# A four-layer transformer kernel: layer 3 pipelined over its groups, and layer 0's side work placed earlier

## The chip, the cores and the metric

The program runs on one core of a Trainium2 chip, in float32, in one launch. The metric is the device time of the launch in microseconds (us). A core has TensorE (PE, with its weight loads shown apart as PEld), VectorE (DVE), ScalarE (ACT), GpSimd (POOL) and SyncE (SP), each with a queue of its own that it works off in order; semaphores tie them together.

## What is computed

Four layers, each an attention and a feed-forward part, and a layer norm after each residual sum. The input is 16 sequences of 256 tokens, 128 features wide. Shortened to the layers that the change touches:

```python
x = _layernorm(x + L0_attn(x))      # 16 heads of 64, causal, bias by distance
x = _layernorm(x + L0_ffn(x))       # one of 8 experts per token, 512 slots each
...                                  # layers 1 and 2
x = _layernorm(x + L3_attn(x))      # 16 heads, q and k to unit length, q times exp(scale), bias b_out
x = _layernorm(x + L3_ffn(x))

def L3_ffn(xf):                     # 4 experts, the best 2 per token
    topk_scores, topk_idx = top_k(xf @ gate_W + gate_b, 2)
    weights = softmax(topk_scores)
    def expert(w1, b1, g1, be1, w2, b2, g2, be2):
        h = relu(layernorm(xf @ w1 + b1, g1, be1))
        return layernorm(h @ w2 + b2, g2, be2)
    return sum(weights * expert_outputs[topk_idx]) + xf
```

## The kernel before

The tokens are worked on in `GROUPS` = 8 groups of two sequences, 512 tokens, which lie as `NT` = 4 tiles of 128 tokens by 128 features. `x_all` holds the tokens of all groups in SBUF through the whole program. `x_tok` is the group now worked on, `xT` the same turned, features by tokens, and `r_tok` takes the residual sum. The eight PSUM banks are written out by number. There is no scheduler: the order on every engine is the order in which the instructions are written, and a `Block` gives each engine its own piece, with a meeting of the engines at its end. A loop body ends with `end_of_body`, in which POOL clears the body's semaphores.

`attention` (L416) serves layers 0, 1 and 3. It goes over 16 pairs of heads and sequences (`n_it`), i = 0 to 15, plus some steps to empty the pipe. In a step PE makes the scores of pair i in two of banks 0 to 3 (L492), multiplies values of pair i-4 in bank 6 (L530) and turns probabilities of pair i-3 in banks 4 and 5 (L509). DVE takes the row maximum (`row_max`: L604 and L611 in layer 3, L598 in layer 0), the reciprocal of the sums of pair i-1 (L617), then copies the values' result (L622) and half of the turned probabilities (L628). ACT does four exponentials (L718) and the other half of the turned ones (L739). POOL multiplies the probabilities of pair i-1 by the reciprocals (L682 in layer 3, L677 and L679 in layer 0), two operations of it per step in layer 3. The scores of pair i wait for the exponentials of pair i-2, since they share banks. At the end PE multiplies by the output weights (L546) and DVE adds the residual (L632).

Layers 0 and 1 pass a `side` to it, a set of functions that is called in each step on every engine and puts other work there: on DVE between the reciprocal and the copies, on PE between values and turning. Layer 0's is `norm_and_route0` (L1129), which normalises the group before (root by `rsqrt`, L285 to L292, eight small dependent operations), finds each token's expert, counts slots, and writes the tokens out by POOL. Its projections come as `items`, 2 ahead of step 0 and the others during the first steps by the list `during`.

Layer 3 has no side work. Each of its groups is one body of a loop, in a row:

```python
with nc.Fori(0, GROUPS) as g:
    take_x("l3x", g)                       # L398 copy, L404 turn, L410 copy
    l3_attention()                         # L2338 projections, L2392 turning, then attention
    post_norm("l3n")                       # L343 statistics, rsqrt, L354 scaling, L371 turning
    l3_experts()
    post_norm("l3m", last=True, group=g)   # the same, and the store of the result by SP
    end_of_body()
```

`l3_experts` makes the gate scores (L2431) and the up projections of the four experts (L2437), picks the best two on DVE (L1414 to L1438), adds the bias and takes statistics of each expert (L2509, L2513, L2516), and its root. ACT then normalises (L2471); PE turns (L2450), ACT applies relu (L2479), PE multiplies down (L2437 again), and the same bias, statistics and root follow for the outputs, whose weighted sum goes into `r_tok` (L2536, L2543, L2544).

## Time and profile before

| | us |
|---|---|
| median of three runs | 4243.66 |
| the runs | 4234.35 to 4249.37 |
| profiled execution | 4230.03 |
| its span, first to last instruction | 4228.2 |

| engine | busy us | share of the span |
|---|---|---|
| PE | 3168.5 | 75% |
| DVE | 2652.1 | 63% |
| PEld | 2015.7 | 48% |
| ACT | 1891.4 | 45% |
| POOL | 1046.1 | 25% |

The shares are means over stages that differ. A stage is read by the engine that works without a pause in it and by what ends the pauses of the others. In the rows further down, the bracket at the end of a row is the idle time of that engine just before the row, with the instruction that ended it.

### The profile page before, as it was taken

Reading aid. Unit: us, or ns where it says so; the run is one execution under the profiler, and the core shown is the slowest. Engines: PE = TensorE matmul, PEld = TensorE weight load, DVE = VectorE, ACT = ScalarE, POOL = GpSimd, SP = SyncE. Lnnn points to the kernel's source line nnn. Section 1 sums busy time; section 2 is a strip of 40 time slices with the busy share of each in tenths; the row PEclk is TensorE's granted clock in tenths of the full one; section 3 lists DMA queues with packets and bytes.
Section 4 is the critical chain, followed back from the end, with each engine's and each line's share of the span. In section 5 each row is a group of like instructions: output and inputs, shape, how many; then the busy total and the mean of one; then the engine's idle time right before and its main releaser. Section 6 shows DMA issues by size and latency. Waiting matters only on the chain. (4 is left out here: it accounts for less than half of the span.)

```text
span 4228.2 us, 66824 instructions
## 1 busy us (share of the span) xinstructions
PE 3168.5 (75%) x22126; PEld 2015.7 (48%) x22126; DVE 2652.1 (63%) x8334; ACT 1891.4 (45%) x5236; POOL 1046.1 (25%) x1285
## 2 busy tenths in 40 slices
PE   5987888557888888888577877778766766756756
PEld 3554445334555555455344444445444444444444
DVE  3665666216666566674566666666767667667667
ACT  1554455214545345453333444433635635645645
POOL 0443344104444334450000000000203303303303
PEclk9999999779999999998788888888878878878878
DMA  2000000220000000000100000000000000000000
GB/s 96 1 6 3 3 3 3 83 74 3 4 1 4 4 4 4 1 4 1 39 1 1 0 0 0 0 0 1 1 4 1 4 4 1 4 4 1 4 4 4
DMA packets 21395, 39.96 MB, mean 9 GB/s; under 512 B 2172, under 2 KB 16541, under 8 KB 19928
## 3 DMA queue, kind: packets, MB, share of 16 engines
q1 hardware_dynamic: 18792, 31.82, 2.2%
q0 software_dynamic: 2304, 4.37, 0.4%
q8 instruction: 161, 2.64, 0.3%
q14 instruction: 138, 1.13, 0.1%
HBM read 27.86 MB, written 8.68 MB: 9 GB/s over the span
## 5 line engine op out<-in xcount | busy, mean ns | idle before, releaser
L682 POOL TENSOR_TENSOR prob<-prob,rsum 128x512 f32<-128x512 f32 x512 | 521.8, 1040 | 827.4 <-DVE rsum L617 826.3
L530 PE MATMUL banks<-probT,bigC 128*64 128x256 f32 (+1 forms) x3072 | 397.0, 379 | 150.6 <-DVE probT L628 79.6
L492 PE MATMUL banks<-bigB,bigA 64*128 64x256 f32 (+1 forms) x3072 | 418.9, 394 | 78.5 <-ACT prob L718 32.4
L604 DVE TENSOR_REDUCE nmax<-banks 128x4 f32<-128x1024 f32 x256 | 313.2, 1224 | 126.4 <-PE banks L492 126.0
L530 PEld LDWEIGHTS banks<-probT,bigC 128*64 128x64 f32 x3072 | 199.5, 138 | 335.4 <-ACT probT L739 194.3
L492 PEld LDWEIGHTS banks<-bigB,bigA 64*128 64x128 f32 x3072 | 259.4, 197 | 205.0 <-issue 67.1
L718 ACT ACTIVATE prob<-banks,nmax,tiny 128x256 f32<-128x256 f32 x512 | 284.3, 566 | 70.0 <-DVE nmax L611 66.6
L739 ACT ACTIVATE probT<-banks 128x512 f32<-128x512 f32 (+1 forms) x384 | 213.9, 557 | 188.1 <-PE banks L509 187.8
L718 ACT ACTIVATE prob<-banks,nmax 128x256 f32<-128x256 f32 x512 | 237.9, 477 | 123.7 <-DVE nmax L604 123.6
L628 DVE COPY probT<-banks 128x512 f32<-128x512 f32 (+1 forms) x384 | 246.5, 642 | 48.7 <-PE banks L509 42.8
L677 POOL TENSOR_TENSOR prob<-prob,rsum 128x256 f32<-128x256 f32 x256 | 156.6, 612 | 453.6 <-DVE rsum L617 452.7
L509 PEld LDWEIGHTS banks<-w_const,prob 64*128 64x128 f32 x5632 | 212.5, 142 | 117.2 <-issue 95.2
L509 PE MATMUL banks<-w_const,prob 64*128 64x64 f32 x5632 | 262.8, 233 | 0.9
L622 DVE COPY bigA<-banks 128x256 f32<-128x256 f32 x384 | 158.2, 412 | 133.2 <-PE banks L530 127.7
L718 ACT ACTIVATE prob<-prob,nmax 128x128 f32<-128x128 f32 (+1 forms) x512 | 225.9, 445 | 21.4 <-DVE nmax L598 21.4
L480 PE MATMUL banks<-xT,home_l 128*128 128x512 f32 x320 | 172.6, 666 | 50.1 <-issue 22.1
L2338 PE MATMUL banks<-home_l0a,xT 128*128 128x512 f32 x384 | 183.4, 641 | 7.9 <-PEq L395 7.9
L2083 DVE TENSOR_TENSOR bigD<-bigD,w_const 128x1024 f32<-128x1024 f32 x128 | 149.5, 1219 | 49.4 <-ACT bigD L1987 49.4
L587 DVE SCALAR_TENSOR_TENSOR bigD<-banks,w_const 128x512 f32<-128x512 f32 x160 | 108.9, 687 | 100.3 <-PE banks L480 100.3
L598 DVE CUSTOM_DVE_ANT_0 prob<-banks,bias_t 128x128 f32<-128x128 f32 (+1 forms) x512 | 152.1, 353 | 28.6 <-PE banks L492 27.3
L404 PE MATMUL banks<-w_const,x_tok 128*128 128x128 f32 x64 | 16.9, 416 | 195.5 <-DVE x_tok L398 195.5
L1910 PE MATMUL banks<-bigC,bigB 32*128 32x512 f32 (+1 forms) x768 | 157.1, 599 | 0.2
(495 smaller groups left out, 6575.8 us busy)
## 6 DMA issues: line engine op xcount, KB each, us to landing
home_l<-in_l1f SPq DMA_DIRECT2D x1, 2321.5 KB, 13.1
bigA<-in_l0f SPq DMA_DIRECT2D x4, 578.0 KB, 3.8
bigB<-in_l0f SPq DMA_DIRECT2D x4, 578.0 KB, 5.7
home_l<-in_l2f SPq DMA_DIRECT2D x1, 2312.0 KB, 10.3
home_l0a<-in_l3a SPq DMA_DIRECT2D x1, 2120.0 KB, 9.0
home_l0a<-in_l0a SPq DMA_DIRECT2D x1, 2048.0 KB, 10.5
slots<-prob SPq DMA_DIRECT2D x2, 1024.0 KB, 6.7
bigC<-rpe_rows SPq DMA_DIRECT2D x1, 2048.0 KB, 7.9
```

The costliest lines, as they stand in the source:

```text
L480: last = nc.tensor.matmul(bank[item_bank[n]][:, col:col + wide], l, r, start=True, stop=True)
L492: mm = nc.tensor.matmul(bank[2 * (i % 2) + e][:, qc * S:qc * S + keys[qc]], bigA[half(e), c, b * S + qc * P:b * S + qc * P + P], keys_of(c ...
L509: tr = nc.tensor.transpose(bank[4 + r][:, at(e, m):at(e, m) + HD], prob[half(r), i % 4, e, qc, kc * P:(kc + 1) * P], ident[half(r), half(r)])
L530: mm = nc.tensor.matmul(bank[6][half(e), q0:S], bigC[:, b * SC + kc, v_col(2 * c + e):v_col(2 * c + e) + HD], probT[:, i % 2, e, kc * S:kc ...
L604: reduced = dve.tensor_reduce(nmax[:, i, :, :], banks[:, 2 * (i % 2):2 * (i % 2) + 2, :] .rearrange("p e (q t) -> p e q t", q=SC), op=ALU. ...
L622: dve.tensor_copy(bigA[:, c, b * S:(b + 1) * S], bank[6][:, 0:S]).then_inc(out_done, 1)
L628: dve.tensor_copy(half_of(i, 1), turned(1)).then_inc(dve_copy, 1)
L682: pool.tensor_tensor(v, v, rsum[:, i, e, :].unsqueeze(2).broadcast_to([P, SC, S]), ALU.mult)\
L718: act.activation(prob[:, i % 4, e, qc, 0:keys[qc]], src, ACT.Exp, bias=nmax[:, i, e, qc:qc + 1], scale=factor, accum_out=sums[:, i, e, qc: ...
L739: act.activation(half_of(j, 0), turned(0), ACT.Copy).then_inc(act_copy, 1)
L1910: nc.tensor.matmul(cut(ring(n, g)[:, :], n), kT[rows(g), b * SC + kc, :], qT[rows(g), t, :, 0:queries(n)], start=True, stop=True).then_inc ...
L2338: nc.tensor.matmul(bank[i % 8][:, :], xT[:, t * P:(t + 1) * P], W("l3a", w)[:, h * 512:(h + 1) * 512], start=True, stop=True).then_inc(mad ...
```

## The change

In layer 3 the groups overlap. Side work (`l3_side`) goes into the attention of group g: the norm after the attention of group g-1, its gate, best two, weights, up projections, statistics and root of the four experts; the last norm of group g-2 and its store; and taking and turning x of group g+1. After the attention stands `l3_rest`, the second half of the experts of group g-1, which begins with ACT's normalising. The experts' hidden and output tiles move from `bigA` to `bigD`, and the weighted sum is kept in `other`. The loop covers groups 2 to 6; groups 0, 1 and 7 are written out, and the norm of group 6 and the norm, experts and last norm of group 7 follow in a row with the old functions.

In layer 0 `norm_and_route0` becomes `l0_side`. The statistics and the root stand ahead of step 0, the scaling in step 0 instead of 2, and the rest is spread anew over the steps. x of the next group is copied by POOL in step 5, turned by PE in step 13 and copied by ACT in step 14, so `take_x` is called for the first group only, and the residual is read from `x_all`. The value projections spread over six steps. The loop covers groups 1 to 6, the last is written out.

`attention` gets `late`, a side function at the end of DVE's step, a call `vector(dve, -1)` ahead of step 0, and a piece for SP.

```diff
         def attention(...)
-                    base = x_tok[:, :, :]
+                    base = x_tok[:, :, :] if residual is None else residual
...
+                    if side is not None:
+                        side.vector(dve, -1)
...
+                        if side is not None:
+                            side.late(dve, i)
...
-        def norm_and_route0(group):
+        def l0_side(behind, ahead):
...
             def tensor(pe, i):
-                if i == 3:
+                if norm and i == 1:
                     pe.wait_ge(x_done, NT)
...
+                if ahead is not None and i == 13:
+                    pe.wait_ge(x_next_in, 1)
...
-            attention("l0h", ..., lead=2, during=[4] * 3 + [2] * 5, ...)
+            attention("l0h", ..., lead=2, during=[4] * 3 + [2] * 2 + [1] * 6, ..., residual=x_all[:, bass.ts(group, NT), :])
...
+        def l3_side(behind, done, ahead):
...
+            def tensor(pe, i):
+                if behind is not None and i == 2:
+                    pe.wait_ge(x_done, NT)
+                    for t in range(NT):
+                        last = nc.tensor.transpose(bank[7][:, t * P:(t + 1) * P], x_tok[:, t, :], ident)
+                    last.then_inc(turned, 1)
+                if behind is not None and i == 3:
+                    pe.wait_ge(xt, 1)
...
+                if behind is not None and 4 <= i < 4 + E4:
+                    e = i - 4
+                    if e >= 1:
+                        pe.wait_ge(ubias, e)
...
+                if ahead is not None and i == 16:
+                    pe.wait_ge(taken_next, 1)
...
+            def vector(dve, i):
...
+                if behind is not None and 5 <= i < 5 + E4:
+                    e = i - 5
+                    dve.wait_ge(up, e + 1)
+                    dve.tensor_tensor(hid_n[:, e, :, :], v3(bank[7][:, :], NT),
+                                      b1[:, e * P:(e + 1) * P].unsqueeze(1).broadcast_to([P, NT, P]), ALU.add).then_inc(ubias, 1)
...
+                if behind is not None and i == 10:
+                    mxs, h1, h2 = chains["top"] = top2_last(dve, chains["r"])
...
+                if done is not None and i == 13:
+                    chain = Chain(dve, p_step)
+                    dve.wait_ge(p_mean, NT)
+                    chain(dve.tensor_scalar(var_p, mv_p[:, :, 1], LN_EPS, None, ALU.add))
+                    rsqrt(dve, chain, var_p, rstd_p, newton[:, 16:16 + NT])
...
+            def sync(sp):
+                sp.wait_ge(p_done, NT)
...
-        with nc.Fori(1, GROUPS) as g:
-            take_x("l0x", g)
-            l0_attention(norm_and_route0(g - 1))
+        with nc.Fori(1, GROUPS - 1) as g:
+            l0_attention(g, l0_side(g - 1, g + 1))
             end_of_body()
+        end_of_loop()
+        l0_attention(GROUPS - 1, l0_side(GROUPS - 2, None))
+        end_of_body()
...
-        with nc.Fori(0, GROUPS) as g:
-            take_x("l3x", g)
-            l3_attention()
-            post_norm("l3n")
-            l3_experts()
-            post_norm("l3m", last=True, group=g)
+        take_x("l3x", 0)
+        l3_attention(l3_side(None, None, 1))
+        end_of_part()
+        l3_attention(l3_side(0, None, 2))
+        l3_rest()
+        end_of_part()
+        with nc.Fori(2, GROUPS - 1) as g:
+            l3_attention(l3_side(g - 1, g - 2, g + 1))
+            l3_rest()
             end_of_body()
         end_of_loop()
+        l3_attention(l3_side(GROUPS - 2, GROUPS - 3, None))
+        l3_rest()
+        end_of_part()
+        post_norm("l3p", last=True, group=GROUPS - 2, src=other)
+        post_norm("l3n")
+        l3_experts()
+        post_norm("l3m", last=True, group=GROUPS - 1)
+        end_of_part()
         all_stored()
```

PE in layer 3's attention, before: a step is turning of probabilities, scores, values.

```order
L509 MATMUL banks<-w_const,prob 128x64 x16
L492 MATMUL banks<-bigB,bigA 128x256 x4
L530 MATMUL banks<-probT,bigC 64x256 x4
L509 MATMUL banks<-w_const,prob 128x64 x16
L492 MATMUL banks<-bigB,bigA 128x256 x4
```

PE in the same place after, steps 5 and 6 of a middle group (L510 is the turning, L493 the scores, L531 the values of before's L509, L492 and L530):

```order
L493 MATMUL banks<-bigB,bigA 128x256 x4
L531 MATMUL banks<-probT,bigC 64x256 x4
L2413 MATMUL banks<-home_l,xT 128x128 x4
L510 MATMUL banks<-w_const,prob 128x64 x16
L493 MATMUL banks<-bigB,bigA 128x256 x4
L531 MATMUL banks<-probT,bigC 64x256 x4
L2413 MATMUL banks<-home_l,xT 128x128 x4
L510 MATMUL banks<-w_const,prob 128x64 x16
```

An expert's up projection (L2413, which in steps 5 to 7 waits for DVE's L2456) now stands between values and turning, and so ahead of the next step's scores.

DVE in layer 3's attention, before, one step and the next maximum:

```order
L604 TENSOR_REDUCE nmax<-banks 128x4
L611 TENSOR_TENSOR nmax<-nmax,tiny 128x4
L617 RECIPROCAL rsum<-sums 128x4
L622 COPY bigA<-banks 128x256
L628 COPY probT<-banks 128x8x64
L604 TENSOR_REDUCE nmax<-banks 128x4
```

DVE after, one of steps 5 to 8 of a middle group (L610 is the maximum, L634 the last copy):

```order
L610 TENSOR_REDUCE nmax<-banks 128x4
L617 TENSOR_TENSOR nmax<-nmax,tiny 128x4
L623 RECIPROCAL rsum<-sums 128x4
L2456 TENSOR_TENSOR bigD<-banks,home_l 128x512
L2460 BN_STATS stats<-bigD 128x6 x4
L2463 BN_AGGR mv<-stats 128x2 x4
L628 COPY bigA<-banks 128x256
L634 COPY probT<-banks 128x8x64
L610 TENSOR_REDUCE nmax<-banks 128x4
```

Bias sum, statistics and aggregation of one expert, which stood in `l3_experts`, now lie between the reciprocal and the two copies.

## Rows read from the trace of the kernel before

**Rows 1.** Timeline and one tile's instructions: layer 3's stages (start us, us, engine, line)

```profile
L398 DVE COPY x_tok<-x_all x8: 426/426/428, 2974.9 to 4074.3; 128x512 f32 x8
...
3643.15 0.69 DVE L636 TENSOR_TENSOR acc<-x_tok,home_l0a 128x512 f32<-128x512 f32 x1 [0.39 <-PEq L2370]
3709.34 0.87 DVE L343 BATCH_NORM_STATS2 stats<-r_tok 128x6 f32<-128x128 f32 x4 [0.37 <-PEq L473]
3712.31 1.12 DVE L354 TENSOR_SCALAR x_tok<-r_tok,mv,rstd 128x128 f32<-128x128 f32 x4
3727.20 3.19 ACT L2471 ACTIVATE bigA<-bigA,newton,rstd 128x128 f32<-128x128 f32 x8 [2.88 <-DVE newton L2524]
3736.68 2.05 PE L2437 MATMUL banks<-home_l,bigC 128*128 128x128 f32 x16
3738.91 0.68 DVE L2536 SCALAR_TENSOR_TENSOR r_tok<-x_tok,banks 128x512 f32<-128x512 f32 x1
3750.84 0.87 DVE L343 BATCH_NORM_STATS2 stats<-r_tok 128x6 f32<-128x128 f32 x4 [0.60 <-PEq L2427]
3760.06 0.43 DVE L398 COPY x_tok<-x_all 128x512 f32 x1 [5.03 <-issue]
3762.96 22.80 PE L2338 MATMUL banks<-home_l0a,xT 128*128 128x512 f32 x48 [0.98 <-PEq L395]
```

**Rows 2.** Busy by stretch: us, PE, PEld, DVE, ACT, POOL busy, PEclk, DMA, GB/s

```profile
3643.00:3656.00 13.00, 8.69 (x56) 6.28 (x56) 7.21 (x13) 8.51 (x30) 5.52 (x6) 0.67 0.01 1
3656.00:3692.00 36.00, 31.83 (x378) 19.68 (x376) 29.85 (x60) 32.01 (x104) 23.37 (x24) 0.98 0.00 1
```

**Rows 3.** Timeline, steps of layer 3's attention

```profile
3644.41 1.23 DVE L604 TENSOR_REDUCE nmax<-banks 128x4 f32<-128x1024 f32 x1 [0.56 <-PE banks L492]
3648.29 4.26 PE L492 MATMUL banks<-bigB,bigA 64*128 64x256 f32 x16 [3.14 <-ACT prob L718]
3656.47 1.23 DVE L604 TENSOR_REDUCE nmax<-banks 128x4 f32<-128x1024 f32 x1 [1.42 <-PE banks L492]
...
3683.92 1.23 DVE L604 TENSOR_REDUCE nmax<-banks 128x4 f32<-128x1024 f32 x1 [0.24 <-PE banks L492]
3685.03 0.71 PE L509 MATMUL banks<-w_const,prob 64*128 64x64 f32 x16
3685.33 0.17 DVE L617 RECIPROCAL rsum<-sums 128x4 f32<-128x4 f32 x1
3685.58 1.08 PE L492 MATMUL banks<-bigB,bigA 64*128 64x256 f32 x8
3685.58 2.04 POOL L682 TENSOR_TENSOR prob<-prob,rsum 128x512 f32<-128x512 f32 x2 [1.02 <-DVE rsum L617]
3685.81 0.69 DVE L628 COPY probT<-banks 128x512 f32<-128x512 f32 x1
3689.97 1.23 DVE L604 TENSOR_REDUCE nmax<-banks 128x4 f32<-128x1024 f32 x1 [0.24 <-PE banks L492]
```

**Rows 4.** Timeline, DVE's small operations beside POOL in layers 0 and 1

```profile
436.33 0.61 POOL L677 TENSOR_TENSOR prob<-prob,rsum 128x256 f32<-128x256 f32 x1 [30.45 <-DVE rsum L617]
436.34 0.63 DVE L285 TENSOR_SCALAR rstd<-var_e 128x4 int32<-128x4 int32 x1
...
1359.98 0.66 DVE L1766 TENSOR_TENSOR bigB<-banks,other 128x512 f32<-128x512 f32 x1
...
1371.92 3.03 DVE L1778 SCALAR_TENSOR_TENSOR bigB<-bigB,tiny 128x128 f32<-128x128 f32 x4
...
1375.89 0.83 DVE L1784 BATCH_NORM_STATS2 stats<-bigB 128x6 f32<-128x128 f32 x4
```

**Rows 5.** Timeline, start of a group of layer 0

```profile
419.89 0.43 DVE L398 COPY x_tok<-x_all 128x512 f32 x1 [4.17 <-issue]
...
422.50 3.75 PE L480 MATMUL banks<-xT,home_l0a 128*128 128x512 f32 x4 [1.02 <-PEq L395]
...
426.29 0.69 DVE L582 TENSOR_SCALAR bigB<-banks 128x512 f32<-128x512 f32 x1 [5.98 <-PE banks L480]
...
439.81 0.93 PE L492 MATMUL banks<-bigB,bigA 64*128 64x128 f32 x8 [1.29 <-DVE bigB L582]
```

More of the change, by code:

```diff
@@ L327, in _, with post_norm @@
                     sp.wait_ge(stored, 16 * GROUPS + 1)
-        def post_norm(tag, last=False, group=None, keep=False, first=None, turn=True):
+        def post_norm(tag, last=False, group=None, keep=False, first=None, turn=True, src=None):
             stat_done, mean_done, step_s = bsem(f"{tag}_stat"), bsem(f"{tag}_mean"), bsem(f"{tag}_step")
             x_done, xt_done = bsem(f"{tag}_x"), bsem(f"{tag}_xt")
+            src = r_tok if src is None else src
             y = to_put if last else x_all[:, bass.ts(group, NT), :] if keep else x_tok
@@ L573, in _ @@
                         out(t)
+                if side is not None and side.sync is not None:
+                    @block.sync
+                    def _(sp):
+                        side.sync(sp)
                 @block.vector
@@ L1127, in _ @@
                     fetch(pool)
-        def norm_and_route0(group):
+        def l0_side(behind, ahead):
+            group = behind
+            norm = behind is not None
             n = NT * NE
@@ L1190, in vector @@
                 if i == 4:
-                    dve.wait_ge(logits, 1)
-                    lgp = t3(bank[6][:, 256:256 + n])
-                    step(dve.tensor_reduce(col(mx), lgp, op=ALU.max, axis=AX))
-                    dve.tensor_tensor(t3(lg), lgp, spread(mx), ALU.subtract).then_inc(shifted, 1)
-                if i == 5:
                     dve.wait_ge(exped, 1)
@@ L1225, in vector @@
-                if i == 11:
-                    step(dve.tensor_scalar(col(over), col(over), -1.0, 1.0, ALU.mult, ALU.add))
-                    dve.tensor_tensor(gate0[:, bass.ts(group, NT)], gate0[:, bass.ts(group, NT)], col(over), ALU.mult).then_inc(kept, 1)
+                    dve.sem_inc(fetched_counts, 1)
             def scalar(act, i):
-                if i == 4:
+                if norm and i == 2:
                     act.wait_ge(turned, 1)
                     act.activation(xT2[:, :], bank[6][:, :], ACT.Copy).then_inc(xt_done, 1)
-                if i == 5:
+                if norm and i == 4:
@@ L1234, in scalar @@
                     act.wait_ge(shifted, 1)
                     act.activation(ex, lg, ACT.Exp).then_inc(exped, 1)
+                if ahead is not None and i == 14:
+                    act.wait_ge(next_turned, 1)
+                    act.activation(xT[:, :], bank[7][:, :], ACT.Copy).then_inc(next_xt, 1)
             def gpsimd(pool, i):
-                if i == 3:
+                if norm and i == 2:
                     pool.wait_ge(x_done, NT)
                     pool.tensor_copy(x_all[:, bass.ts(group, NT), :], to_put[:, :, :])
-                if i == 10:
+                if ahead is not None and i == 5:
+                    pool.tensor_copy(x_tok[:, :, :], x_all[:, bass.ts(ahead, NT), :]).then_inc(x_next_in, 1)
@@ L1242, in gpsimd, with l0_attention @@
+                if norm and i == 11:
                     pool.wait_ge(placed, 1)
-                if 10 <= i < 10 + NT:
-                    put_token(pool, i - 10)
-            return Side(tensor, vector, scalar, gpsimd, before_values, before_out, 3, None)
-        def l0_attention(side=None):
+                if norm and 11 <= i < 11 + NT:
+                    put_token(pool, i - 11)
+            return Side(tensor, vector, late, scalar, gpsimd, before_values, before_out, 3, 13, None)
+        def l0_attention(group, side):
@@ L2322, in l3_attention @@
+        def l3_attention(side):
             qtok, ktok = bigD, bias_t[:, :, :].rearrange("p h s -> p (h s)").rearrange("p (t n) -> p t n", t=NT)
@@ L2401, in l3_attention @@
             attention("l3h", lambda c: bigB[:, c, :], lambda h: h * HD, False, W("l3a", "wo"), row_scale=v3(rn[:, 0:64], NT),
-                      bias=W("l3a", "bo"))
+                      bias=W("l3a", "bo"), side=side)
         def l3_experts():
```

331 lines of the change are left out of this document (286 added, 45 removed).

## The prediction

> **What bounds the kernel now.** I cut one group of layer 3 at its boundaries [rows 1] and took the busy shares of its attention [rows 2]. Layer 3 takes 4228.2 - 2974.9 = 1253.3 us, eight groups at a pace of (4074.3 - 2974.9)/7 = 157.1 us; the last, without a loop end behind it, 153.9. The reader is to see the stages: 2.9 us to take x (3760.06 to 3762.96), 66.2 attention (3643.15 to 3709.34), 17.9 norm and first half of the experts (to 3727.20, where ACT begins to normalise), 23.6 second half (to 3750.84), 9.2 last norm and loop end (to 3760.06, of it 5.0 idle, so 4.2 norm), and the remainder of 37.3 projections and turning.
>
> The attention is where the work is put, so its slack prices everything. In a steady step [rows 3] DVE does row maximum, scale, reciprocal and two copies from 3683.92 to 3686.50, 2.58 us, and then waits 0.24 us for PE's scores; ACT is 32.0 us busy of 36.0 [rows 2]. From 3644.41 to 3689.97 are 15 steps; the eleven after the fifth maximum (3656.47) take 33.5 us, 3.04 each. So **DVE has about 0.44 us to spare in a step**; beyond that each us on DVE lengthens the step, since the next row maximum stands behind it on the same engine.
>
> **Layer 3: removed.** A middle group loses taking x (2.9), norm and first half of the experts (17.9), and the last norm (4.2). Of the second half the sum of 2x and a bias (0.68, L2536 [rows 1]) leaves DVE and the second pair no longer waits for DVE's root, some 0.6 more: 22.3 for 23.6. What stays is 37.3 + 66.2 + 22.3 + 5.0 = 130.8 us, plus what the attention grows by, called d. **Break-even for a middle group is d = 26.3.**
>
> **Added to the attention, on DVE.** From the norm's rows [rows 1]: statistics begin at 3709.34 and the scaling of x at 3712.31, so statistics (0.87) and aggregation (0.36) are 1.2 us and nine small dependent steps 1.8, 0.20 each. By these sizes: norm of the group before, 1.2 + 1.8 + 1.1; four experts at 0.68 + 0.87 + 0.4 = 1.95; top-two 0.97 twice and 0.8; weights 1.25; norm of the group before that, 1.2 + 1.8 + 1.1; sum and copy 1.1; the experts' root 2.0; gate 0.2. That is 23.7 us, about what is removed. None of it is new; the question is what it costs where it now stands.
>
> Most of it now runs while POOL multiplies the probabilities, two products of about 1.0 us in each step. [Rows 4] show what that does. L285 starts 0.01 us after a POOL product of 0.61 and takes 0.63 us for a step that costs 0.20 elsewhere, ending just behind it. Four L1778 operations take 3.03 us beside two such products of layer 1 and a copy, for 128 columns each. Not held up are statistics (L1784, 0.83 for four) and a sum that reads a bank (L1766, 0.66). So a DVE operation that takes two tiles of SBUF, or scales one, gets through only between two POOL products. In layer 3 the pair starts 0.25 us after the reciprocal (L617 3685.33, POOL 3685.58 [rows 3]), just ahead of the side work: of a chain the first operation passes, the second ends at about 1.25, the third at 2.3, the rest cost 0.20 again. **A chain of three or more costs some 1.65 us more than its work**, and there are five (x, top-two's end, weights, root, scaled output): 8.2.
>
> The Trainium skill, "SBUF — State Buffer", section "SBUF: two separate sides", calls that shared port pair an exclusive lock held for the whole instruction, against DVE operations with two SBUF inputs or in a two-port mode. By that rule the SBUF-to-SBUF copy of the next x at step 15, which no row shows beside POOL, is held up too: up to 1 us a group, and by it the total would be 7 higher. For products and scalings the trace agrees (L1778, L285).
>
> A middle group's attention, from row maximum to row maximum; where DVE sets it, 2.60 + its side work:
> - Steps 0 to 3. The first to the fifth maximum is 12.1 us now. The stage gets 0.7 ahead of its first maximum (1.2 of statistics, 0.56 of them in a wait), the root (1.8), x beside POOL (2.7), and a chain over three engines: PE turns x, ACT copies it, PE makes the gate's scores, and only then turns step 0's probabilities. Following it through, the fifth maximum comes 3.6 us later than now. In this stretch PE is granted 0.67, a mean of 1.2 and 2.4 GHz, after an idle 3.14 us, and 16 score matmuls take 4.26 us [rows 3] where 8 take 1.08 at 2.4 GHz. PE will wait more here, so I add 1.5: +5.1.
> - Step 4: 2.60 + 0.97 and some waiting for PE, 4.0.
> - Steps 5 to 7: PE waits for DVE's bias sum of the expert before, multiplies the next expert, turns probabilities, and only then makes the next scores: scores 1.08 + 0.24 + maximum 1.23 + scale and reciprocal 0.25 + bias sum 0.68 + 0.1 + expert 1.03 (half of L2437's 2.05) + turning 0.71 = 5.3 each [rows 1, 3]. DVE alone would need 4.6.
> - Step 8: 4.7. Step 9: 3.6. Step 10, top-two's end, 5.05. Step 11, statistics, 3.85. Step 12, weights, 5.3. Step 13, nine-step root, 6.05. Step 14, scaled output, 5.25.
> Steps 4 to 14 sum to 53.7 against 33.4: +20.3. Step 15 gets 1.4 for sum and copy, the tail 1.3 for turning the next x on PE. The last root (2.0) lies in DVE's waits for PE's output projection at the end; without that cover it costs its 2.0. **d = 5.1 + 20.3 + 2.7 = 28.1.** Bounds: 20, if POOL holds nothing up; 34, if PE has 1.2 GHz through steps 5 to 7 too (its 2.8 us in the chain nearly double in each).
>
> Group 1 has no finished group to normalise (steps 11, 13 and 14 lose 0.8 + 3.0 + 2.2): d = 22. The last takes no next x: 26. Group 0 has only the next x: 2. So after: group 0 2.9 + 37.3 + 66.2 + 2 + 5.0 = 113.4; group 1 152.8; five at 158.9, 794.5; the last 156.8; then in a row the norm of group 6 (4.8), the norm, experts (17.9 + 23.6) and final norm of group 7 with its store (9.2 - 3.2 = 6.0): 52.3. Total 1269.8, **+16.5 us**.
>
> **Layer 0.** take_x goes seven times: 419.89 to PE's first projection at 422.50 [rows 5], 18.3 us. The root moves from step 1, where the keys for which PE idled 1.29 us stood behind it, to ahead of the first keys, where DVE is idle 5.98 us [rows 5]: covered, worth 1.3 a group. But four transposes of x and eight narrow logit products, some 0.6 and 1.0 us, now stand in steps 1 and 2, which PE sets, and give that back: about 0. The counting chain keeps its operations, a step apart; the value projections are spread over steps 5 to 10, the same PE work. Turning the next x costs PE and ACT 0.6 each in steps 13 and 14, partly hidden: 0.4 a group, 3 in all. **-15.5 us**; bounds -32 (the root's 1.3 and the waits for logits all won) and -3 (the moved PE work shows in full).
>
> Loop ends: layer 0 has as many, layer 3 too. Straight-written copies cost no loading that shows: layer 3's groups keep one pace from the first on [rows 1].
>
> Sum: +16.5 - 15.5 = +1. The profiled execution took 4230.03, 1.8 outside its span and 0.3% below the median 4243.66; put on the median: **4245 us**, within 0.3% (12.7 us, about what a measurement of this kernel can tell from no change).
>
> **Rivals.**
> A. *The side work hides.* If ACT and PE catch up after a long step, or DVE's operations find more gaps, d is 21: seven groups at -7, 4196. For it: DVE is idle 6 us of 36 in the steady stretch [rows 2]. Against: L285 and L1778 are let through one to a product.
> B. *PE's clock with the new chain*, slower: waiting for DVE in steps 1 to 7, PE is granted 1.2 GHz for longer, d is 33, +35: 4280. It decides once steps 5 to 7 are over 6.5 us each. For it: 0.67 in the opening. Against: 0.98 in the steady stretch, and PE would be busy some 70% of steps 5 to 7.
> C. *PE's waits spread*, stopping it ahead of the probabilities in every step, so that nothing overlaps: 4310. The order of PE speaks against it: only steps 2 to 7 hold such a wait.
>
> **Numbers.** Forecast 0.36, A 0.32, B 0.27, C 0.05. Range 4194 to 4284, which takes in the times of A and B. Faster by over 0.3% is A and the forecast's low end, 0.34; slower is B, C and the high end, 0.31; within, 0.35.
>
> **What would show it.** Layer 3's loop pace: 159 us (152 for A, 164 for B). First to last row maximum of a middle group about 70 us for 45.6. Small operations of about 1 us in steps 10, 12 and 13, two to a chain. Steps 5 to 7 at 5.3 us with DVE waiting for PE's scores. Layer 0's pace shorter by 2 us. I am wrong if steps with side work stay at 3 us, or if the second half of the experts is not 22 to 23 us.

## The result and the profile after

The changed kernel takes 4215.97 us (median of 9 runs, 4205.3 to 4228.35), the kernel before beside it 4243.04 (9 runs, 4233.72 to 4249.37): ratio 0.9941, 95% interval 0.9926 to 0.9955, so 19 to 31 us faster. The forecast was 4245, no change. The time lies within its range of 4194 to 4284, but the case it called likeliest did not come.

The page of the kernel after: span, busy time by engine, TensorE's granted clock in 40 slices, the queues that load instructions (packets, MB, share).

```profile
span 4217.3 us, 66456 instructions
...
PE 3195.0 (76%) x22126; PEld 2036.1 (48%) x22126; DVE 2664.9 (63%) x8257; ACT 1879.8 (45%) x5229; POOL 1052.0 (25%) x1292
...
PEclk9999999779999999998788888889898887888887
...
q8 instruction: 122, 2.00, 0.2%
q14 instruction: 120, 0.98, 0.1%
```

Busy times hardly differ from before. What differs is the last pair; the kernel before had

```profile
q8 instruction: 161, 2.64, 0.3%
q14 instruction: 138, 1.13, 0.1%
```

First the place I had worked out: VectorE's timeline of the kernel after, in the attention of a middle group of layer 3, steps 5 to 6 and 12 to 13 (start us, us, engine, line, operation, idle before it).

```profile
3595.36 1.22 DVE L610 TENSOR_REDUCE nmax<-banks 128x4 f32<-128x1024 f32 x1 [0.24 <-PE banks L493]
...
3596.86 0.66 DVE L2456 TENSOR_TENSOR bigD<-banks,home_l 128x512 f32<-128x512 f32 x1
3597.55 0.87 DVE L2460 BATCH_NORM_STATS2 stats<-bigD 128x6 f32<-128x128 f32 x4
...
3600.38 1.23 DVE L610 TENSOR_REDUCE nmax<-banks 128x4 f32<-128x1024 f32 x1 [0.24 <-PE banks L493]
...
3628.78 0.83 DVE L2482 TENSOR_TENSOR tiny<-tiny 128x4 f32<-128x4 f32 x1
3629.65 0.99 DVE L2483 TENSOR_TENSOR tiny<-tiny 128x32 f32<-128x32 f32 x1
3630.68 0.19 DVE L2484 TENSOR_TENSOR tiny<-tiny 128x32 f32<-128x32 f32 x1
...
3632.53 1.22 DVE L610 TENSOR_REDUCE nmax<-banks 128x4 f32<-128x1024 f32 x1
...
3634.20 1.05 DVE L285 TENSOR_SCALAR tiny<-tiny 128x4 int32<-128x4 int32 x1
3635.28 0.95 DVE L286 TENSOR_TENSOR newton<-tiny 128x4 f32<-128x4 f32 x1
3636.27 0.16 DVE L287 TENSOR_TENSOR newton<-newton,tiny 128x4 f32<-128x4 f32 x1
...
3638.39 1.21 DVE L610 TENSOR_REDUCE nmax<-banks 128x4 f32<-128x1024 f32 x1
```

Against [rows 3], where a step lasted 3.04: step 5 lasts 3600.38 - 3595.36 = 5.02, with VectorE waiting 0.24 for TensorE's scores at its end, and step 13 lasts 5.86. In each chain two small operations last 0.8 to 1.05 and the next are back at 0.2, as [rows 4] let one expect; POOL's pair (L692, 3634.18, 2.04 us) lies beside them. From the first to the last row maximum this group takes 69.7 us for 45.6.

Then the place that I had not looked at. Layer 1's code is the same in both kernels. TensorE's timeline around a jump of layer 1's loop, before (the jump at 1429.30):

```profile
1426.92 0.63 PE L1507 MATMUL banks<-w_const,x_tok 128*128 128x128 f32 x4 [0.35 <-DVE x_tok L1625]
1433.25 5.49 PE L480 MATMUL banks<-xT,home_l 128*128 128x512 f32 x6 [5.70 <-issue]
```

and after (the jump at 1423.89):

```profile
1421.38 0.63 PE L1552 MATMUL banks<-w_const,x_tok 128*128 128x128 f32 x4 [0.25 <-DVE x_tok L1670]
1424.23 4.13 PE L481 MATMUL banks<-xT,home_l 128*128 128x512 f32 x9 [2.23 <-PEq L191]
```

TensorE begins 3.95 us after the jump in the one and 0.34 in the other. The DMA view of that pass says why: kernel before, 1429.3 to 1562.4 us (queue: packets, MB, share),

```profile
q0 software_dynamic: 128, 0.26, 0.8%
q8 instruction: 9, 0.15, 0.5%
q14 instruction: 5, 0.04, 0.1%
```

and kernel after, 1423.9 to 1553.6 us:

```profile
q0 software_dynamic: 128, 0.26, 0.7%
```

In the kernel before each pass loads its code anew; in the changed one a pass loads none. It is so in all four passes that follow such a jump. I take q8 for TensorE's code and q14 for VectorE's, since it is those engines whose idle time ends with the packets, and since instructions added on VectorE alone (e12 below) take away q14's packets in layer 0.

For what follows, each profile is cut at four marks: "layer 0" from its first row maximum to the last group's statistics, "layer 1" from the first group's first row maximum to the last group's, "layer 3" from its first row maximum to the end. Between before and after: start +3.1, layer 0 679.6 to 666.9 (-12.7), from there to layer 1 +2.6, layer 1 883.0 to 874.3 (-8.7), from there to layer 3 -1.0, layer 3 1211.8 to 1217.6 (+5.8); in all -10.9, the difference of the spans. The medians differ by 27: the profiled execution of the kernel before took 4230.03, 13 less than its median, and the changed kernel's took 4219.16, 3 more than its own. A stretch of a single profile strays too. The unchanged code of layer 0 takes 679.6, 676.5 and 673.0 in the profiles of the kernel before, e2 and e4, and the changed one 663.5 to 669.9 in six profiles (after, e1, e3, e5, e6, e13).

### The profile page after: what moved, and what is told of

It reads as the page before. It is cut to its first block and busy times, and to the rows that moved or that the text cites. A ratio compares the mean times of both kernels' runs of the same rounds, so it can differ in the third digit from the quotient of the medians.

```text
span 4217.3 us, 66456 instructions
## 1 busy us (share of the span) xinstructions
PE 3195.0 (76%) x22126; PEld 2036.1 (48%) x22126; DVE 2664.9 (63%) x8257; ACT 1879.8 (45%) x5229; POOL 1052.0 (25%) x1292
## 5 line engine op out<-in xcount | busy, mean ns | idle before, releaser
L692 POOL TENSOR_TENSOR prob<-prob,rsum 128x512 f32<-128x512 f32 x512 | 523.3, 1043 | 942.2 <-DVE rsum L623 941.0
L531 PE MATMUL banks<-probT,bigC 128*64 128x256 f32 (+1 forms) x3072 | 410.9, 389 | 165.4 <-DVE probT L634 123.5
L493 PE MATMUL banks<-bigB,bigA 64*128 64x256 f32 (+1 forms) x3072 | 433.8, 406 | 96.1 <-DVE bigB L588 36.4
L610 DVE TENSOR_REDUCE nmax<-banks 128x4 f32<-128x1024 f32 x256 | 312.8, 1222 | 113.8 <-PE banks L493 112.8
L531 PEld LDWEIGHTS banks<-probT,bigC 128*64 128x64 f32 x3072 | 207.0, 142 | 365.2 <-issue 163.3
L493 PEld LDWEIGHTS banks<-bigB,bigA 64*128 64x128 f32 x3072 | 269.7, 204 | 197.3 <-issue 62.6
L634 DVE COPY probT<-banks 128x512 f32<-128x512 f32 (+1 forms) x384 | 246.6, 642 | 90.7 <-PE banks L510 86.3
L510 PE MATMUL banks<-w_const,prob 64*128 64x64 f32 x5632 | 270.9, 237 | 6.8 <-POOL prob L689 6.4
L510 PEld LDWEIGHTS banks<-w_const,prob 64*128 64x128 f32 x5632 | 217.9, 146 | 117.0 <-issue 92.6
L2651 PEld LDWEIGHTS banks<-home_l0a,xT 128*128 128x128 f32 x384 | 77.6, 205 | 198.5 <-issue 189.9
```

The costliest lines, as they stand in the source:

```text
L493: mm = nc.tensor.matmul(bank[2 * (i % 2) + e][:, qc * S:qc * S + keys[qc]], bigA[half(e), c, b * S + qc * P:b * S + qc * P + P], keys_of(c ...
L510: tr = nc.tensor.transpose(bank[4 + r][:, at(e, m):at(e, m) + HD], prob[half(r), i % 4, e, qc, kc * P:(kc + 1) * P], ident[half(r), half(r)])
L531: mm = nc.tensor.matmul(bank[6][half(e), q0:S], bigC[:, b * SC + kc, v_col(2 * c + e):v_col(2 * c + e) + HD], probT[:, i % 2, e, kc * S:kc ...
L610: reduced = dve.tensor_reduce(nmax[:, i, :, :], banks[:, 2 * (i % 2):2 * (i % 2) + 2, :] .rearrange("p e (q t) -> p e q t", q=SC), op=ALU. ...
L634: dve.tensor_copy(half_of(i, 1), turned(1)).then_inc(dve_copy, 1)
L692: pool.tensor_tensor(v, v, rsum[:, i, e, :].unsqueeze(2).broadcast_to([P, SC, S]), ALU.mult)\
```

## Experiments

### One layer at a time

e1_l0_only has layer 0 changed and layer 3's loop as before; e2_l3_only has the reverse.

```diff
 e1_l0_only, against the changed kernel
-        take_x("l3x", 0)
-        l3_attention(l3_side(None, None, 1))
-        ...
+        with nc.Fori(0, GROUPS) as g:
+            take_x("l3x", g)
+            l3_attention(None)
+            post_norm("l3n")
+            l3_experts()
+            post_norm("l3m", last=True, group=g)
```

```diff
 e2_l3_only, against the changed kernel
-        with nc.Fori(1, GROUPS - 1) as g:
-            l0_attention(g, l0_side(g - 1, g + 1))
+        with nc.Fori(1, GROUPS) as g:
+            take_x("l0x", g)
+            l0_attention(norm_and_route0(g - 1))
```

> Layer 0 as changed, layer 3 as before. Theory T (each part does what its steps in the trace show: layer 0 wins about 13 us, layer 3 loses about 5, and the rest of the measured difference lies in where the profiled execution of before stood among its runs): 13 to 20 us faster, 0.9953 to 0.997. Rival R1 (layer 0 wins all of the measured 27 us): 0.9936. Rival R2 (the gain is layer 3's): 1.000.

> Layer 3 as changed, layer 0 as before. Theory T: layer 3 takes 1258 to 1260 us for 1253, ratio 1.000 to 1.0015. Rival R1: 1.000. Rival R2 (layer 3 wins some 15 to 25 us once several executions are compared, as the single profile of before was a short one): 0.994 to 0.9965.

Layer 0 alone: 4205.07 us, ratio 0.9929 (0.9916 to 0.9942), 25 to 36 us faster. Layer 3 alone: 4249.42, ratio 1.0022 (1.001 to 1.0033), 4 to 14 slower. Both expectations were missed, of 13 to 20 us faster and of at most 6 slower. So layer 0 gives twice the 15.5 of the prediction, and layer 3 costs some 9 for 16.5. In e1's profile layer 0 is 663.5 (-16.1, near the forecast) and layer 1 is 870.1 (-12.9), with code that was not touched; it also loads no code there. In e2's layer 1 is 887.8 with all its packets.

### POOL's products cut short

```diff
-                                v = prob[:, i % 4, e, :, :]
+                                v = prob[:, i % 4, e, :, 0:8 if tag == "l3h" else S]
...
```

in the changed kernel (e3_after_short_pool) and in the one before (e4_before_short_pool): in layer 3, 8 of 256 columns of the probabilities are scaled by their sum, the rest is left out.

> The changed kernel, with POOL multiplying only the first 8 of 256 columns of the probabilities in layer 3, so that the others stay unnormalised. Theory L (a POOL product holds up DVE's operations on two tiles of SBUF, or that scale one, to its end): steps 10, 12, 13 and 14 of a middle group lose about 1.7 us each and step 1 some of it, first to last row maximum 69.7 falls to 60 to 62. Rival (the long steps come from the semaphore waits of the chains, not from POOL): stays at 69 to 70. Both: steps 5 to 7 stay near 5.0, since PE's chain is theirs.

> The kernel before, with the same cut of POOL's work in layer 3 (probabilities mostly unnormalised). Theory L and its rival alike: first to last row maximum stays at 44.5 to 45.6, since no side work stands beside POOL and POOL is not what a step waits for; the end of the attention may come up to 2 us earlier per group.

The changed kernel falls by 69 us to 4147.17 (ratio to the kernel before 0.9792, 0.9773 to 0.981; the work left out is in it), the one before stays at 4235.42 (one run), with 44.5 to 45.6 from first to last row maximum as expected. The middle group's stretch falls from 69.7 to 59.9 (60 to 62 expected). Step 13 of that kernel, VectorE's timeline:

```profile
3591.36 0.14 DVE L2490 TENSOR_SCALAR tiny<-tiny 128x4 f32<-128x4 f32 x1
3591.53 0.23 DVE L285 TENSOR_SCALAR tiny<-tiny 128x4 int32<-128x4 int32 x1
3591.79 0.16 DVE L286 TENSOR_TENSOR newton<-tiny 128x4 f32<-128x4 f32 x1
```

0.23 and 0.16 for 1.05 and 0.95. Steps 10 and 12 to 14 shrink from 4.78, 5.64, 5.86, 5.12 to 3.18, 4.18, 4.24, 3.99, and steps 5 to 7 stay at 5.01: these TensorE sets, as the sum had it. That VectorE's small operations wait for POOL's products is thereby shown. The Trainium skill, "SBUF — State Buffer", section "SBUF: two separate sides", calls the shared port pair an exclusive lock. The trace agrees: beside products of 1.0 us the held operations take 0.83 to 1.05, and beside the short ones 0.16 to 0.23.

### Where the added work stands

e5_every_second puts each expert's first half in every second step instead of in four steps in a row; e6_norm_in_rest takes the last normalising out of the attention and puts it at the start of `l3_rest`.

```diff
 e5_every_second
-                if behind is not None and 4 <= i < 4 + E4:
-                    e = i - 4
+                if behind is not None and i in (4, 6, 8, 10):
+                    e = (i - 4) // 2
...
-                if behind is not None and i == 9:
+                if behind is not None and i == 6:
                     top2_first(dve, chains["r"], lg, (2, 3))
```

(VectorE's part of an expert goes to steps 5, 7, 9 and 11 in the same way.)

```diff
 e6_norm_in_rest
...
-            l3_attention(l3_side(g - 1, g - 2, g + 1))
-            l3_rest()
+            l3_attention(l3_side(g - 1, None, g + 1))
+            l3_rest(g - 2)
...
```

> The changed kernel with the first half of the four experts' work in every second step (TensorE in 4, 6, 8, 10, VectorE one step later) instead of in four steps in a row. Code lies as in the changed kernel. Rival B (TensorE's added matmuls plus VectorE's chain hold four steps in a row at 5.0 us each, since neither can run ahead): with a free step between them the four sink to 4.2 to 4.6 and the free ones stay near 3.2, the stretch falls by 2 to 5 us, 4188 to 4208. Theory D (the steps cost what VectorE's instructions in them cost, wherever they stand): the sum of the steps stays at 69.7 within 1 us, 4212 to 4222.

> The changed kernel with the last normalising (statistics, root, scaling, store) taken out of the next attention block and put at the start of the second half of the experts, where VectorE idles 5.9 us; the result of the combination goes to a buffer of its own. Code lies as in the changed kernel. Theory D (row maximum to row maximum VectorE's own queue is what a step lasts, as the sum had it: steps 11, 13, 14 and 15 carry this work at 1.2 to 2.4 us over the base): the first-to-last stretch falls from 69.7 to 62 to 65 us and the second half of the experts grows by at most 1, 6 passes, 4180 to 4192. Rival B (TensorE's queue sets these steps): the stretch stays above 68 and the time within 0.2% of 4216.

e5: 4222.29 us (ratio 0.9967, 0.9949 to 0.9985), no better than the changed kernel. Steps 5 to 9 now last 4.0 to 4.2 each where they lasted 5.0, 5.0, 5.0, 4.2 and 3.35, 2.0 less in all; steps 10 and 11, which now carry an expert's work too, last 5.55 and 5.35 for 4.8 and 4.2, and step 14 7.1 for 5.1. The stretch is 71.6 for 69.7. The four steps are cheaper apart, as B had it, though those between them take 4.0 and not its 3.2, and the layer isn't cheaper, as D had it, though D's 69.7 within 1 us was missed as well. In step 14 VectorE waits 0.88 us for TensorE's turning and 1.13 for its scores, where the changed kernel's step 14 has neither wait; that is the 2.0, and what delays TensorE there stays open. e6: 4205.63 (0.9924, 0.991 to 0.9939), 10 us better than the changed kernel, where 24 to 36 were expected. The attention's stretch fell to 66.0, a little less than to the 62 to 65 expected, and in `l3_rest` the norm cost more than nothing:

```profile
3657.05 0.29 DVE L638 TENSOR_TENSOR r_tok<-banks,acc 128x128 f32<-128x128 f32 x1 [1.50 <-PE banks L547]
3657.72 0.87 DVE L2585 BATCH_NORM_STATS2 stats<-other 128x6 f32<-128x128 f32 x4 [0.38 <-PEq L474]
...
3659.11 0.17 DVE L285 TENSOR_SCALAR tiny<-tiny 128x4 int32<-128x4 int32 x1
...
3660.81 1.12 DVE L2595 TENSOR_SCALAR to_put<-other,tiny 128x128 f32<-128x128 f32 x4 [0.15 <-DVE tiny L292]
3663.87 0.69 DVE L2603 TENSOR_TENSOR bigD<-banks,home_l 128x512 f32<-128x512 f32 x1 [1.94 <-PE banks L2550]
```

Here the whole norm lasts 4.2 us at 0.2 a step, POOL being at rest, and 1.94 us of VectorE's idle time are left. The pace (first row maximum to first row maximum) sank from 158.9 to 157.0 on the mean of four passes, less than the 3.7 of the stretch. The rest, 1.8, probably went into the stage where the norm now stands; no row here shows it.

### Is it where the code lies?

Theory P: a loop whose code fits what the engine holds is not loaded again at its jump, and whether it fits depends on where its first instruction lies; so the changed kernel's peeled copies moved layer 1's loop into a place where it fits. Rival Q: layer 0's changed work leaves something behind that speeds layer 1.

Four kernels change nothing but where code lies. Their added instructions wait on a semaphore that is already set. Written out for the one with the least:

```diff
 e13_after_few_pe: the changed kernel, 2 instructions of TensorE in the opening (two waits go into one)
+                @block.tensor
+                def _(pe):
+                    for _ in range(4):
+                        pe.wait_ge(stored, 1)
```

```diff
 e12_before_dve_moved: the kernel before, 22 of VectorE
                     dve.memset(zeros, 0.0).then_inc(cleared, 1)
+                    for _ in range(44):
+                        dve.wait_ge(stored, 1)
```

e8_before_moved has 216 of TensorE and 22 of VectorE ahead of the kernel before, e9_after_moved 50 of VectorE in the opening and 158 of TensorE and 56 of VectorE between layers 1 and 2 of the changed one. e9's block in the opening has an empty piece for TensorE; a block brings 3 instructions of an engine by itself, as e8's expectation counts (213 waits, all later code 216 further on), so TensorE's code of layer 1 lies 3 further on there.

> The kernel before with nothing changed in any layer; in the opening, where TensorE and VectorE idle, 213 and 19 instructions stand that wait on a semaphore already set, so that all later code lies 216 (TensorE) and 22 (VectorE) instructions further on, which is how far it lies from the kernel before in layer 1 of the changed kernel. Theory P (the unchanged layer 1 runs shorter in the changed kernel because its loop's code is no longer loaded again at each jump, and this depends on where the code lies): in layer 1's loop the 9 + 5 instruction packets of each pass go to 0, TensorE's first matmul after the jump comes 0.3 us after it instead of 3.5 to 4.0, layer 1 takes 9 to 13 us less; in layer 0's loop VectorE's 5 packets a pass go to 0 and x is taken 2.7 us earlier in 6 passes, up to 16 us less; layer 3's loop loses TensorE's 9 packets and keeps VectorE's, which sets its start, so no change. Together 4216 to 4234. Rival Q (layer 1 is shorter because of what layer 0's changed work leaves behind, its clock or its buffers): no packet count changes and the time stays within 0.1% of 4240.

> The changed kernel with nothing changed in any layer, its code moved in the same way: 50 instructions of VectorE in the opening, 158 of TensorE and 56 of VectorE between layers 1 and 2, where both idle. Theory P: the loop of layer 0 loses VectorE's 5 packets a pass and that of layer 3 all 9 + 5; layer 1's stays at 0. After layer 3's jump the projections start 0.3 us after it instead of 3.8, so 4 or 5 passes are 3.3 us shorter, 13 to 17 us; in layer 0 VectorE starts 3 us earlier after the jump, which is worth between 0 and 3 us in each of 5 passes. Together 4185 to 4203. Rival Q: 4216 within 0.1%, and the packets stay.

> The kernel before with 22 instructions of VectorE added in the opening, while it waits there for the first loads (they wait on a semaphore already set), and nothing else. Theory P: layer 0's loop loses VectorE's 5 packets a pass and its stretch falls from 679.6 to about 660 us as in e8; layer 1's loop keeps TensorE's 9 packets, layer 3 stays. 4215 to 4225 against 4240 of the kernel before. Rival Q (what lies where is no matter, the edits alone are): 4240 within 0.1%.

> The changed kernel with TensorE's code 2 instructions further on (two waits on a semaphore already set, in the opening) and nothing else. Theory P, with the measured packets of all kernels so far: layer 1's loop is held whole only while its 1743 TensorE instructions touch 7 blocks of 256, and in the changed kernel they fill them to the last; with 2 more they touch 8, 9 packets a pass come back, TensorE starts 3.7 us later after each of 4 jumps, and layer 1 takes 874 + 13 to 18 us: 4229 to 4236. Rival Q: 4216 within 0.1%.

Packets of a pass (TensorE's + VectorE's) and length in us of each stretch, from the profiles:

```
kernel                 layer 0        layer 1            layer 3         median
before                 0+5  679.6     9+5  883.0         9+5  1211.8    4238 to 4243
e12, before, moved     0+0  659.9     9+0  902.5         9+5  1212.4    4228.72
e8,  before, moved     0+0  659.5     9+0 in 3 of 4      0+5  1211.6    4229.76
                                           894.2
e2,  layer 3 only      0+5  676.5     9+5  887.8         9+0  1224.6    4249.42
e1,  layer 0 only      0+5  663.5     0+0  870.1         0+5  1212.3    4205.07
after                  0+5  666.9     0+0  874.3         9+5  1217.6    4215.97
e13, after, 2 more     0+5  669.9     9+0 in 2 of 4      9+5  1221.0    4228.33
                                           884.2
e9,  after, moved      0+0  627.1     9+0  892.0         0+0  1204.9    4204.63
e11, e1, moved         0+0  627.1     9+0 in 1 of 4      0+5  1211.9    4192.25
                                           881.2
e10, e6, moved         0+0  627.5     9+0 in 1 of 4      0+5  1189.8    4151.10
                                           877.1
```

The last two kernels are described below.

Rival Q falls: with not a unit of work changed, packets vanish and come back. e12 (ratio 0.9966, 0.9953 to 0.9979) is 9 to 20 us faster than the kernel before, by 22 waits, though its 4228.72 is above the 4215 to 4225 expected. In its profile layer 0 is 19.7 shorter and layer 1 19.5 longer, for which see the clock below. In e8 layer 3's loop loses TensorE's 9 packets in every pass. e13 has two instructions more than the changed kernel and is some 9 to 12 slower (by ratio and by median), ratio 0.9962 (0.9949 to 0.9975); TensorE after the second jump (1423.8 us) of its layer 1:

```profile
1428.71 1.22 PE L486 MATMUL banks<-xT,home_l 128*128 128x512 f32 x1 [6.83 <-issue]
```

It loads in two of four passes where four were expected, and e8, whose layer 1 lies as in the changed kernel, in three of four where none was. e9 was to load nothing in layer 1 and loads in all four passes; its 4204.63 is just above the 4185 to 4203 expected.

The place of TensorE's code alone does not decide it there. Ahead of layer 1, TensorE has the same code in e10 and e11 as in the changed kernel and e1, and only VectorE's is moved by 49; each loads in one pass of four, where the changed kernel, e1, e3, e5 and e6 load in none of their 20. So the changed kernel's layer 1 lies on an edge: 2 or 3 instructions of TensorE, or a shift of VectorE's alone, bring loads back. For layer 0 (VectorE's packets) and layer 3 (TensorE's) the place of the code is shown to be the cause. For layer 1 it is shown that the loads can come and go with the same work, but not what decides it from pass to pass.

The Trainium skill, "Runtime: NRT & Kernel Launch", section "Instruction fetch mechanics", says that an engine's code comes in blocks of 16 KiB, 256 instructions, that TensorE holds 128 KiB, and that a taken branch whose target is not in the current window of two pages forces a fetch before work goes on. For TensorE the trace agrees on the block: packets of 16.4 KB (2.00 MB in 122), 9 for a pass that reloads. On the window it does not: a pass of layer 1's loop has 1743 TensorE instructions in the trace (832 matmuls, 832 weight loads, 79 of the sequencer), 6.8 blocks, and jumps back with no packet. VectorE's packets differ too, 8.2 KB (0.98 MB in 120).

With 6.8 blocks the loop touches seven or eight of them by where it begins. e13's expectation supposes that seven are held and eight are not. By the count of the program's instructions, and with one offset fitted to all kernels, that fits the loops of layers 1 and 3 in before, after, e1 and e2. No trace shows where a block begins, so it stays a supposition. What VectorE holds stays open.

e8's 4229.76 lies inside the 4216 to 4234 expected, but by other amounts than forecast. It did not gain what its layers did (its layer 0 -20.1): its 216 waits stood ahead of work and the start took 112.7 us for 88.7. e9's instructions between the layers cost some 20 as well (1199.8 us from layer 1 to layer 3 for the changed kernel's 1179.5).

What a jump costs is more than the load. The same stretch of layer 0 on VectorE, kernel after (the jump at 503.49), and then a kernel without VectorE's loads, e10_best (the jump at 474.06):

```profile
506.45 0.49 DVE L1201 BATCH_NORM_STATS2 stats<-r_tok 128x6 f32<-128x128 f32 x2 [3.86 <-issue]
508.75 0.49 DVE L1201 BATCH_NORM_STATS2 stats<-r_tok 128x6 f32<-128x128 f32 x2 [1.81 <-issue]
...
511.33 0.69 DVE L588 TENSOR_SCALAR bigB<-banks 128x512 f32<-128x512 f32 x1
```

```profile
474.44 0.87 DVE L1213 BATCH_NORM_STATS2 stats<-r_tok 128x6 f32<-128x128 f32 x4 [1.27 <-PEq L191]
...
477.40 0.69 DVE L600 TENSOR_SCALAR bigB<-banks 128x512 f32<-128x512 f32 x1
```

Two waits for code, which by the difference of the two kernels cost 2.6 and 1.9 us, put the root's end 4.5 later; the first keys (L588) stand behind it at 7.84 us from the jump for 3.34. A few steps on the lag is 7.2 us, and it lasts to near the end of the pass. From jump to jump the pass takes 87.1 us and 80.1; the mean of five passes is 87.4 and 79.8. The windows of the two passes (us, busy by engine, granted clock; the second ends 0.7 us ahead of its jump) show the clock beside it:

```profile
503.50:590.60 87.10, 73.10 (x586) 43.36 (x586) 53.65 (x238) 43.28 (x159) 35.52 (x70) 0.94 0.01 3
```

```profile
474.00:553.50 79.50, 70.58 (x586) 41.62 (x586) 53.65 (x238) 43.30 (x159) 35.60 (x70) 0.98 0.01 3
```

In layer 1 the clock goes with the rest of the scatter: the first pass behind a jump, before, e12 and after,

```profile
1299.20:1305.00 5.80, 2.26 (x3) 1.18 (x4) 0.15 (x1) 0.00 (x0) 0.00 (x0) 0.50 0.03 8
1299.20:1429.30 130.10, 108.21 (x832) 70.07 (x832) 84.95 (x228) 59.79 (x174) 53.71 (x51) 0.97 0.01 3
```

```profile
1286.00:1423.00 137.00, 114.33 (x832) 74.27 (x832) 85.09 (x228) 59.87 (x174) 53.77 (x51) 0.93 0.01 3
```

```profile
1293.10:1299.00 5.90, 4.56 (x10) 1.82 (x10) 3.46 (x5) 0.00 (x0) 2.31 (x2) 1.00 0.00 0
1293.10:1423.90 130.80, 112.10 (x832) 73.48 (x832) 85.12 (x228) 59.79 (x174) 53.72 (x51) 0.95 0.01 2
```

The same 832 matmuls are granted 0.97 or 0.93, with the same code loaded on TensorE. TensorE is busy 114.33 us for 108.21, about as much more as e12's pass is longer, although VectorE loads nothing in it. Why e12 is granted less through the whole layer stays open. In the first 6 us before is granted 0.50, which is 1.2 GHz throughout, and after 1.00, which is 2.4. Layer 1's stretch is 883 to 902 in the five profiles that load in each pass (e4's is 897.6), 870 to 874 in the five that load in none. The kernel before was profiled at the low end of its own, which goes with the 13 us between its profile and its median; the unprofiled runs have no trace, so this stays likely and not shown.

### A version that beats both

e10_best is e6 with VectorE's code moved by 49 in the opening, and TensorE's by 103 and VectorE's by 58 put on queues that idle during the late loads. e11_l0_moved is e1 with the same 49.

```diff
 e10_best, against e6_norm_in_rest
                     dve.memset(zeros, 0.0).then_inc(cleared, 1)
+                    for _ in range(98):
+                        dve.wait_ge(stored, 1)
...
+                @block.tensor
+                def _(pe):
+                    for _ in range(206):
+                        pe.wait_ge(stored, 1)
+
+                @block.vector
+                def _(dve):
+                    for _ in range(116):
+                        dve.wait_ge(stored, 1)
+
                 @block.sync
                 def _(sp):
                     for pk in late:
```

> The changed kernel with the last normalising at the start of the second half of the experts (as in e6) and its code moved by 49 instructions of VectorE in the opening, 103 of TensorE and 58 of VectorE while all wait for the late loads. Theory P: no packets in the loops of layers 0, 1, 2 and 3; layer 0's stretch 627 (as in e9, 40 less than in the changed kernel), layer 1 874, layer 3 1204.7 less 4 jumps of 3.5: 4155 to 4172. Rival B (what the loads cost is hidden once TensorE's queue is as full as here): 4190 or more.

> Layer 0 changed, layer 3 as before, with VectorE's 49 instructions in the opening. Theory P: layer 0's stretch 627 instead of 663.5, layers 1 to 3 as in e1: 4163 to 4175. With e10 this tells what the changed layer 3 is worth when no loop of it loads its code: by e9 and e6 its stretch is 1190 against 1212 here, so this one should be 3 to 15 us slower than e10. Rival R (the changed layer 3 loses however its code lies): this one is faster than e10.

e10: 4151.1 us (ratio 0.9792, 0.9779 to 0.9806), 82 to 94 us faster than the kernel before and below the 4155 to 4172 expected. Layer 0 627.5, layer 1 877.1 with one pass loaded, layer 3 1189.8 with TensorE's loads gone and VectorE's 5 still there, against the forecast of none. e11: 4192.25 (0.9884, 0.987 to 0.9898), where 4163 to 4175 was expected, 41 slower than e10 for 3 to 15: 22 of it layer 3 (1211.9 for 1189.8), and 20 layer 2 (1200.2 for 1180.3), whose loop had fallen into a place where VectorE loads 5 packets a pass, which I had not expected. Beyond those 20, the changed layer 3 is worth 22 us once its last norm stands in the second half and TensorE does not reload.

## Why the prediction was wrong

- **What bounds layer 3, and what a step costs there: right in the main.** The middle group's stretch is 69.7 for "about 70", the projections of the loop's groups lie 159.0 apart on the mean for 158.9. Steps 5 to 7 are 5.0 each (forecast 5.3), step 8 4.2 (4.7), 9 3.35 (3.6), 10 4.8 (5.05), 11 4.2 (3.85), 12 5.6 (5.3), 13 5.9 (6.05), 14 5.1 (5.25); steps 0 to 3 16.5 for 12.1 + 5.1. Only step 4 is off, 5.1 for 4.0: TensorE's first expert lies in it already. The second half of the experts takes 23.2 (3665.66, where ACT begins, to VectorE's last sum) for 22.3, a little over the 22 to 23 given. The copy of the next x, for which up to 1 us more was allowed, takes 0.66 at the median for 0.43 [rows 1]. e3 shows the hold-up by POOL. The list of what is added on VectorE sums to 23.3, not 23.7; nothing rests on it.
- **Layer 3's sum: +16.5 forecast, +5.8 in the profiles, +9 by e2: mis-sized.** It had 5.0 us of loop end in every group. Groups 0 and 1 have no jump behind them and the last pass's jump is not taken: from projections to projections they take 105.3, 150.5 and 156.2, where the sum had 110.5, 152.8 and 158.9, and the last group 153.6 for 156.8. These four are 13.4 too long in the sum; with the tail 2.6 too short, the layer as a whole was put 10.8 too high (1259.0 from taking x to the end, for 1269.8).
- **Layer 0: -15.5 forecast, -12.7 in its own stretch (-16.1 in e1).** Between the means of the three profiles of the old code and the six of the new it is -9.9 (676.4 to 666.5). The size is near in part by luck, since its making was another. TensorE's projections now start 0.3 us behind the jump instead of 5.9, twice the 2.6 forecast, and the root, put first on VectorE, stands there behind VectorE's two loads. Without these the same edit is worth 32 (627.1 in e9 against 659.5 in e8).
- **The step that failed: "Loop ends: layer 0 has as many, layer 3 too. Straight-written copies cost no loading that shows."** The copies did cost no loading of their own; they and layer 0's new code moved all that follows. Layer 1's four jumps stopped loading 9 + 5 packets each, and it takes 8.7 us less in the pair of profiles, some 20 by the means of the five profiles that load in each pass (892.6) and of the five that never do (872.6). Of the 34 us that e1 wins by its median for the 15.5 forecast, its profile has 12.9 in this layer. The page of the kernel before showed the 5.03 of idle time "<-issue" at a jump [rows 1] and 4.17 in layer 0 [rows 5]. I took it for a fixed price of a loop; a good part of it is the price of code that is not held. In e12, where VectorE loads nothing in layer 0, the same idle time at the jump is 1.37 for 4.17. That layer 1's loop was held in every pass is shown; what decides it at the edge on which it lies stays open.
- **The rivals.** A had the nearest time, 4196, but not by its mechanism: d was 24.1 (69.7 - 45.6) in the stretch alone, and it wanted 21 in all. B did not come: steps 5 to 7 stayed at 5.0, below its 6.5. C did not either. None of the three was the one that happened, loads of code that go away in a layer that the change does not touch.
- **From profile to median.** I added a difference to the median as if both kernels strayed alike. The kernel before has a layer 1 that takes 883 or 898 us with the same packets (e4 has its layer 1), and the profile that I worked from had the short one.

## What to carry to other kernels

Read the instruction queues in each loop's window before pricing an edit: a loop that loads code at its jump pays 3 to 8 us a pass here, and adding or removing instructions ahead of it, even in another layer, can start or stop that. When two versions differ by less than a per cent, compare them stage by stage and with the packets of each loop, or the place of the code is measured instead of the edit. And work moved into a full stretch costs its own time there: 24.1 us in the stretch, for the 23.3 that the prediction lists, and no less when the experts were spread over every second step. It pays to put it where its engine already waits and POOL rests, as e6 did with the last norm, though it got back 1.9 us a pass and not the whole 3.7.

## What was not expected of the hardware

- The same loop of 1743 TensorE instructions loads either 9 packets of 16.4 KB in each pass or none, and at the edge (e8, e10, e11, e13) either, from pass to pass. There moving VectorE's code alone (e11 against e1) brought TensorE's packets back in one pass of four.
- VectorE's loads at a jump come one after the other: after the 3.86 us of the first, 1.81 us for the next in the middle of four equal operations. Together they cost a pass of layer 0 about 7 us (87.1 against 80.1).
- A wait on a semaphore that is set already is not free on TensorE: the stage with 158 of them is 20 us longer, 0.13 each if all of it is put on them.
